# A relational GNN layer with a routed FFN on one core: the relation products as three products of rounded parts, x and LN2's rows kept in memory

## The chip, the core and the metric

One core of a Trainium2 chip runs the whole layer as one program. The metric is the device time of one execution in microseconds (us). The kernel is compared with the kernel before in executions on the same chip.

## What is computed

There are 3125 nodes with 256 features, 53125 edges sorted by destination, 16 relations and 8 experts. Cut to what matters:

```python
transformed = jnp.einsum('ni,rio->rno', h, weight)          # h = layernorm(x); weight [16, 256, 256]
msg = transformed[rel_type, src] * norm                      # [53125, 256]
x = x + jax.ops.segment_sum(msg, dst, num_segments=3125)
y = layernorm(x)
# FFN of y: two of eight experts, picked once for all tokens from mean(y) @ Wr + br
h = gelu(y @ W1[e] + b1[e]);  f = sum over the 2 experts of w_e * (h @ W2[e] + b2[e])
x = x + layer_norm(f + y, gamma, beta)
```

## The kernel before, in words

The kernel sums first and multiplies by the relation weights afterwards: for each node and relation it sums the normalised source rows times their edge weights, then multiplies these sums by the 16 weight matrices.

**Start.** x (25 tiles of 128 rows, on chip in the tile `x`) is normalised, and the rows `xn` are written to memory (`xn_d`). The first gather can start when all of them are stored. The edges' indices, keys and weights are turned into columns.

**The edge loop.** The 53125 edges are 416 tiles of 128, taken in 139 groups of three (`gr`). For each tile GpSimd (POOL) issues one indirect DMA (`gath<-xn_d,idx_col`, L439) that fetches 128 rows. It may run up to four groups ahead of VectorE (`lo_ready`). ScalarE rounds the weighted rows (`hi`, L577), VectorE takes the rest (`lo`, L858), and builds for the whole group a matrix of zeros and ones that sends each edge to its node and relation (`sel`, L852). TensorE adds `hi` and `lo` times `sel` into PSUM (L1201, 12 matmuls a group). VectorE adds the sum of the node that two groups share (`carry`, L868), and ScalarE copies the group's window from PSUM into the ring of sums (`evacuate`, L590; L589 as well where the window crosses the ring's end).

**The relation products.** For a tile of 128 nodes TensorE multiplies the ring's sums by `w`: 16 relations times two halves are 32 products of float32 operands, 128x128 by 128x256 (L1223). `plan()` lays up to six of these products behind each group's sums, once the tile's sums are complete, so a tile's 32 products are spread over five to six groups. Of the last two tiles, 44 products come after the last group. Then VectorE adds the result to the tile of x (L877), and the second layer norm follows in small steps over the next groups (L882 to L911, ScalarE's square root at L594). The result `xl` is transposed (L1232) and kept as `acc`.

**Route and FFN.** The mean of all tokens picks two experts. Their weights are split into rounded parts and rests, and each product of the FFN is three matmuls of such float32r parts (`split_product`, L1161 to L1163); together they are 1224 matmuls of 256 columns. `xl` and `x` are still on chip and are read again for the residual (L1094, L1117).

Each engine runs its instructions in program order, and waits for semaphores. SyncE (SP) issues the plain DMAs, also in order. The branch `If(general)` is a slow path for other edge lists and isn't taken here.

Of the kernel before, what the change touches and what calls it, by code (L numbers as in the profile page):

```python
# [13 lines left out]
P = 128  # L14
# [60 lines left out]
UNITS = N_RELS * KH  # L75
PER_GROUP = 6


def plan():

    at, out = 0, []
    for g in range(NGR):
        start = at
        while at < NT * UNITS and at - start < PER_GROUP and GROUPS_FOR[at // UNITS] < g + (at < UNITS):
            at += 1
        out.append((start, at))
    out.append((at, NT * UNITS))
    return out


PLAN = plan()
# [3 lines left out]

DONE_AT = [next(g for g in range(NGR + 1) if PLAN[g][1] >= (t + 1) * UNITS) for t in range(NT)]
assert all(TILES_BEFORE[g] == 0 or DONE_AT[TILES_BEFORE[g] - 1] <= g for g in range(NGR))

# [13 lines left out]
def gnn_ffn(nc, x_in, src_in, dst_in, rel_in, norm_in, w_in, wr_in, br_in, w1_in, b1_in, w2_in, b2_in,  # L112
            gamma_in, beta_in, out):

    xn_d = nc.dram_tensor("xn_d", [NT * P - OFF, D], F32, kind="Internal").ap()

# [3 lines left out]
    with ctx:  # L120
# [18 lines left out]
        x = sb("x", [P, NT, D])  # L139
        acc = sb("acc", [P, KH, ACOLS])  # L140
        r_xl = region(4 * 2 * NG * D)
        xl = at("xl", [P, 2 * NG, D], F32, r_xl)
        r_check = r_xl + 4 * 16 * D
# [3 lines left out]
        fl_row = at("fl_row", [1, 8, NGR + 1], F32, r_check + 4416)  # L147
# [4 lines left out]
        gamma = sb("gamma", [P, D])  # L152
        beta = sb("beta", [P, D])
# [48 lines left out]
        w = at("w", [P, N_RELS, KH, D], F32, r_w)  # L202
        g_hi = at("g_hi", [P, 2, NQ, TG], F32R, r_w)
        g_lo = at("g_lo", [P, 2, NQ, TG], F32R, r_w + 16384)

# [40 lines left out]
        fb_root = at("fb_root", [P, 3], F32, r_agg + 47712)  # L246

# [17 lines left out]
        consts_in, bc_in, w_here = sem("consts_in"), sem("bc_in"), sem("w_here")  # L265
# [54 lines left out]

        block = ctx.enter_context(nc.Block())
# [11 lines left out]
        def _(sp):  # L333
# [14 lines left out]
            for r in range(N_RELS):  # L348
                sp.dma_start(w[:, r, :, :], w_in[r].rearrange("(h p) o -> p h o", p=P)).then_inc(w_here, 16)
# [3 lines left out]
            sp.dma_start(gamma[:], gamma_in.unsqueeze(0).to_broadcast([P, D])).then_inc(bc_in, 16)  # L353
            sp.dma_start(beta[:], beta_in.unsqueeze(0).to_broadcast([P, D])).then_inc(bc_in, 16)


            sp.wait_ge(summed, NGR)
# [27 lines left out]
            with sp.Fori(1, NG // 2 - 1) as i:  # L385
                for b in range(2):
                    store_out(2 * i + b, b)
# [969 lines left out]
```

## Time and profile before

| | |
|---|---|
| median of 3 executions | 774.53 us (772.45 to 774.81) |
| profiled execution, its own time | 776.99 us |
| its span, first to last instruction | 775.1 us |
| mean granted TensorE clock | 0.986 |
| TensorE matmul busy | 710.9 us (92%) |
| VectorE busy | 500.4 us (65%) |
| ScalarE busy | 455.0 us (59%) |
| GpSimd busy | 488.8 us (63%) |

The profile is of one execution. The edge loop takes the stretch from about 31 to 578 us, the products left over take it to 600, routing to 611, and the FFN to the end. Busy time is the union of an engine's instructions; an engine that issues a DMA is counted for the instruction only. A float32 matmul of 256 columns shows as two records, so 1600 records at L1223 are 800 products.

### The profile page before, as it was taken

The numbers are of one execution on the slowest core, as the hardware profiler recorded it, in microseconds if no ns is written. First come the engines' busy times: TensorE is split into PE (matmuls) and PEld (weight loads), VectorE is DVE, ScalarE is ACT, GpSimd is POOL, SyncE is SP. The second block draws the span as 40 slices with busy tenths as digits, with TensorE's granted clock in tenths as the row PEclk, the third lists the DMA queues.
The fourth block names the chain that finished last, engine by engine and source line by source line (L and its number), as shares of the span: only waits on it lengthen the run. The fifth ranks groups of instructions, "written<-read, shape, count | busy, mean of one in ns | idle before, by whom it ended". The sixth has DMA issues, their size and how long they took to land.

```text
span 775.1 us, 14523 instructions
## 1 busy us (share of the span) xinstructions
PE 710.9 (92%) x4571; PEld 661.7 (85%) x4571; DVE 500.4 (65%) x1211; ACT 455.0 (59%) x916; POOL 488.8 (63%) x513
## 2 busy tenths in 40 slices
PE   1179899999999999999999999999999599999993
PEld 0179789999999998999999999999998499999993
DVE  5565667866766667666665766666641676766773
ACT  3465776676677657667666766766640764454450
POOL 5477777777777777777777777777720263353341
PEclk9999999999999999999999999999999699999997
DMA  8863333333333333333333333333325100000001
GB/s 259 287 198 101 104 106 105 103 96 103 103 103 99 103 103 106 103 103 103 103 102 103 103 103 103 104 103 101 103 62 197 57 1 25 27 14 27 27 14 34
DMA packets 38607, 75.57 MB, mean 97 GB/s; under 512 B 7966, under 2 KB 22766, under 8 KB 38538
## 3 DMA queue, kind: packets, MB, share of 16 engines
q0 software_dynamic: 19968, 54.55, 24.4%
q1 hardware_dynamic: 18058, 19.34, 7.7%
q10 hardware_dynamic: 512, 0.85, 0.4%
q8 instruction: 32, 0.52, 0.3%
q14 instruction: 37, 0.30, 0.1%
HBM read 68.30 MB, written 6.41 MB: 96 GB/s over the span
## 4 chain that ended last, share of the span: by engine, by line
PE 81%; DMA 6%; POOL 4%; issue 3%; DVE 3%; ACT 2%; ACTq 0%; SPq 0%; POOLq 0%; DVEq 0%
PE ps L1223 39%; PE ps L1201 22%; PE ps L1161 6%; PE ps L1163 6%; PE ps L1162 6%; DMA gath<-xn_d,idx_col 4%; POOL gath L439 3%; DMA x<-in_x_dram 2%; ACT xn L555 1%; PE ps L1232 1%; DVE lo L858 1%; ACT ring L590 0%; ACT hi L577 0%; DMA xn_d<-xn 0%; DVE sel L852 0%
## 5 line engine op out<-in xcount | busy, mean ns | idle before, releaser
L439 POOL DMA_INDIRECT gath<-xn_d,idx_col x416 | 411.1, 988 | 134.2 <-issue 115.2
L1223 PE MATMUL ps<-w,ring 128*128 128x256 f32 (+1 forms) x1600 | 367.4, 379 | 0.0
L1223 PEld LDWEIGHTS ps<-w,ring 128*128 128x128 f32 (+1 forms) x1600 | 294.3, 189 | 35.1
L577 ACT ACTIVATE hi<-gath,norm_col 128x256 fp32r<-128x256 f32 x416 | 190.5, 502 | 145.6 <-PE ps L1201 79.1
L1201 PE MATMUL ps<-sel,hi 128*128 128x176 f32 (+2 forms) x832 | 191.3, 312 | 23.1 <-DVE lo L858 15.3
L858 DVE SCALAR_TENSOR_TENSOR lo<-gath,norm_col,hi 128x256 fp32r<-128x256 f32 x416 | 184.5, 476 | 25.1 <-ACT hi L577 24.9
L1201 PE MATMUL ps<-sel,lo 128*128 128x176 f32 (+2 forms) x832 | 168.2, 284 | 0.0
L1201 PEld LDWEIGHTS ps<-sel,hi 128*128 128x128 f32 x832 | 137.3, 195 | 32.1 <-issue 15.3
L590 ACT ACTIVATE ring<-ps 128x896 f32 (+1 forms) x139 | 129.3, 930 | 18.3 <-issue 13.6
L852 DVE TENSOR_TENSOR sel<-iota,ps 128x816 fp32r<-128x816 f32 (+1 forms) x139 | 138.0, 993 | 0.7 <-issue 0.4
L868 DVE TENSOR_TENSOR ps<-ps,ring 128x32 f32<-128x32 f32 x138 | 29.8, 216 | 157.3 <-PE ps L1201 106.9
L1201 PEld LDWEIGHTS ps<-sel,lo 128*128 128x128 f32 x832 | 131.0, 195 | 0.0
L688 ACT ACTIVATE g<-ps,b1s 128x256 f32<-128x256 f32 x104 | 43.4, 468 | 63.9 <-PE ps L1163 59.6
L1084 DVE TENSOR_TENSOR g_lo<-g,g_hi 128x512 fp32r<-128x512 f32 x52 | 49.3, 970 | 25.6 <-ACT g_hi L694 25.6
L1161 PE MATMUL ps<-xs_hi,w_lo 128*128 128x256 f32 x208 | 60.2, 290 | 0.5 <-issue 0.5
L1162 PE MATMUL ps<-xs_lo,w_hi 128*128 128x256 f32 x208 | 59.9, 288 | 0.0
L1163 PE MATMUL ps<-xs_hi,w_hi 128*128 128x256 f32 x208 | 59.9, 288 | 0.0
L1161 PE MATMUL ps<-w_hi,g_lo 128*128 128x256 f32 x200 | 56.6, 283 | 0.0
L1162 PE MATMUL ps<-w_lo,g_hi 128*128 128x256 f32 x200 | 56.6, 283 | 0.0
L1163 PE MATMUL ps<-w_hi,g_hi 128*128 128x256 f32 x200 | 56.6, 283 | 0.0
L472 POOL TENSOR_TENSOR var_eps<-mv,eps 128x2 f32<-128x2 f32 (+1 forms) x13 | 2.5, 195 | 81.4 <-DVE mv L1103 81.4
L1161 PEld LDWEIGHTS ps<-xs_hi,w_lo 128*128 128x128 f32 x208 | 41.1, 198 | 0.9 <-issue 0.9
(152 smaller groups left out, 573.6 us busy)
## 6 DMA issues: line engine op xcount, KB each, us to landing
gath<-xn_d,idx_col POOLq DMA_INDIRECT x416, 2.8
w<-in_L_gnn_weight_dram SPq DMA_DIRECT2D x16, 256.0 KB, 5.5
w_all<-in_L_ffn_W_dram SPq DMA_DIRECT2D x8, 512.0 KB, 7.5
out_dram<-o SPq DMA_DIRECT2D x11, 256.0 KB, 2.1
x<-in_x_dram SPq DMA_DIRECT2D x2, 640.0 KB, 8.6
xn_d<-xn SPq DMA_DIRECT2D x2, 640.0 KB, 3.5
w_raw<-in_L_ffn_W_dram SPq DMA_DIRECT2D x2, 512.0 KB, 4.2
x<-in_x_dram SPq DMA_DIRECT2D x1, 768.0 KB, 8.4
```

Of the source, the lines that this page charges most:

```text
L439: nc.gpsimd.indirect_dma_start(out=gath[:, slot, :], out_offset=None, in_=xn_d, in_offset=bass.IndirectOffsetOnAxis(ap=idx_flat[:, j:j + 1 ...
L577: nc.scalar.activation(hi[:, j % (2 * GT), :], gath[:, j % (4 * GT), :], ACT.Copy, scale=norm_flat[:, j:j + 1]).then_inc(hi_ready, 1)
L590: nc.scalar.activation(agg[:, :, :, bass.ds(at0, n)], window, ACT.Copy).then_inc(evacuated, 1)
L688: last = nc.scalar.activation(g[:, u % 2, v, :], bank[u][:, v * TG:(v + 1) * TG], ACT.Gelu, bias=b1s[:, q:q + 1])
L852: V.tensor_tensor(sel[:, gr % 2, 0:n, :], iota[:].unsqueeze(1).to_broadcast([P, n, WK]), win_flat[:, GT * gr:GT * gr + n].unsqueeze(2).to_ ...
L858: V.scalar_tensor_tensor(out=lo[:, j % (2 * GT), :], in0=gath[:, j % (4 * GT), :], scalar=norm_flat[:, j:j + 1], in1=hi[:, j % (2 * GT), : ...
L1084: V.tensor_tensor(g_lo[:, b, 2 * u:2 * u + 2, :], g[:, u % 2, :, :], g_hi[:, b, 2 * u:2 * u + 2, :].bitcast(F32), ALU.subtract).then_inc(g ...
L1161: mm(out_ap, a_lo, b_hi, start=first, stop=False)
L1162: mm(out_ap, a_hi, b_lo, start=False, stop=False)
L1163: return mm(out_ap, a_hi, b_hi, start=False, stop=last)
L1201: done = mm(sums(gr)[:, h, cols], part[:, j % (2 * GT), h * P:(h + 1) * P], sel[:, gr % 2, i, 0:n], start=first and part is hi, stop=last ...
L1223: done = mm(bank[4 + t % 2][0:n, 0:D], agg[:, h, r, col:col + n], w[:, r, h, :], start=k == 0, stop=k == UNITS - 1)
```

## The change

**Products of rounded parts.** The 16 relations are cut into five chunks (3, 3, 3, 3 and 4 relations). A chunk of a tile needs its sums in two parts: ScalarE copies them rounded to float32r (`sum_hi`), VectorE subtracts that from the ring (`sum_lo`). The weights are split the same way once, in groups 1 to 5 (`w_hi` by ScalarE, `w_lo` by VectorE). TensorE then makes three float32r matmuls for each of the products: 18 for a chunk of three relations, 24 for one of four. One chunk goes with each group when its tile is complete; there are 125 chunks, of which 119 are inside the loop and six behind it. `sum_hi` and `sum_lo` have two buffers, so ScalarE waits for the chunk before the last one to be multiplied (`chunk_done`).

**Memory instead of chip.** The split parts need room. So `x` is no longer kept: each tile of x is loaded again from the input into `xt` (three buffers), and the sum and `xl` (two buffers) are written to memory, `x1_d` and `xl_d`. In the FFN, SP loads both again by groups of two tiles (`x1_g`, `xl_g`). gamma and beta are loaded after the edge loop. The load of all experts' W1 waits for the add of the tile before the last, and the load of W2 stands behind the stores and loads just named on SP's queue.

```diff
+CHUNKS = ((0, 3), (3, 6), (6, 9), (9, 12), (12, 16))
...
+            for c, (r0, r1) in enumerate(CHUNKS):
+                sp.dma_start(w[:, r0:r1, :, :], w_in[r0:r1].rearrange("r (h p) o -> p r h o", p=P)
+                             ).then_inc(w_here[c], 16)
...
+            for t in range(NT):
+                b = xt_of(t)
+                sp.wait_ge(x1_ready, t + 1)
+                sp.dma_start(x1_d[t * P:(t + 1) * P, :], xt[:, b, :]).then_inc(x1_stored[b], 16)
+                if t == late:
+                    load_w1()
+                sp.wait_ge(xl_ready, t + 1)
+                sp.dma_start(xl_d[t * P:(t + 1) * P, :], xl[:, t % 2, :]).then_inc(xl_stored[t % 2], 16)
+                if t + 2 < NT - 1:
+                    sp.wait_ge(x1_stored[b], 16 * (t // 2) + 16)
+                    sp.dma_start(xt[:, b, :], x_in[(t + 2) * P - OFF:(t + 3) * P - OFF, :]).then_inc(xt_here[b], 16)
...
+            def weights_hi(c):
+                r0, r1 = CHUNKS[c]
+                act.wait_ge(w_here[c], 16)
+                nc.scalar.activation(w_hi[:, r0:r1, :, :], w[:, r0:r1, :, :], ACT.Copy).then_inc(whi_ready, 1)
+
+            def sums_hi(i):
+                t, c = divmod(i, NC)
+                r0, r1 = CHUNKS[c]
+                if i >= 2:
+                    act.wait_ge(chunk_done, i - 1)
...
+                nc.scalar.activation(sum_hi[:, i % 2, :, 0:r1 - r0, 0:n], agg[:, :, r0:r1, col:col + n], ACT.Copy
+                                     ).then_inc(sumhi_ready, 1)
...
+            def weights_lo(c):
+                r0, r1 = CHUNKS[c]
+                dve.wait_ge(whi_ready, c + 1)
+                V.tensor_tensor(w_lo[:, r0:r1, :, :], w[:, r0:r1, :, :], w_hi[:, r0:r1, :, :].bitcast(F32), ALU.subtract
+                                ).then_inc(wlo_ready, 1)
+
+            def sums_lo(i):
+                t, c = divmod(i, NC)
+                r0, r1 = CHUNKS[c]
+                dve.wait_ge(sumhi_ready, i + 1)
+                col, n = t * P % RN, rows_of(t)
+                V.tensor_tensor(sum_lo[:, i % 2, :, 0:r1 - r0, 0:n], agg[:, :, r0:r1, col:col + n],
+                                sum_hi[:, i % 2, :, 0:r1 - r0, 0:n].bitcast(F32), ALU.subtract).then_inc(sumlo_ready, 1)
...
-                    done = mm(bank[4 + t % 2][0:n, 0:D], agg[:, h, r, col:col + n], w[:, r, h, :], start=k == 0,
-                              stop=k == UNITS - 1)
...
+                pe.wait_ge(sumlo_ready, i + 1)
+                for r in range(r0, r1):
+                    for h in range(KH):
+                        done = split_product(bank[b][0:n, 0:D], sum_hi[:, i % 2, h, r - r0, 0:n],
+                                             sum_lo[:, i % 2, h, r - r0, 0:n], w_hi[:, r, h, :], w_lo[:, r, h, :],
+                                             r == 0 and h == 0, r == N_RELS - 1 and h == KH - 1)
+                done.then_inc(chunk_done, 1)
```

VectorE's program in the loop, one group of before: `ps<-ps,ring` is the carry, `sel` opens the next group.

```order
L852 TENSOR_TENSOR sel<-iota,ps 128x816
L858 SCALAR_TENSOR_TENSOR lo<-gath,norm_col,hi 128x256 x3
L864 TENSOR_LOAD place_95
L864 ISA x2
L868 ISA
L868 TENSOR_TENSOR ps<-ps,ring 128x2x16
```

The same group of the changed kernel:

```order
L970 TENSOR_TENSOR sel<-iota,ps 128x816
L976 SCALAR_TENSOR_TENSOR lo<-gath,norm_col,hi 128x256 x3
L982 TENSOR_LOAD place_93
L982 ISA x2
L986 ISA
L986 TENSOR_TENSOR ps<-ps,ring 128x2x16
L1000 TENSOR_TENSOR sum_lo<-ring,sum_hi 128x2x384
```

One instruction of 768 elements a partition (1024 for the chunk of four relations) has come in behind the carry, and the next group's `sel` and `lo` stand behind it.

TensorE's program in the loop, the end of a group's sums and what follows, before:

```order
L1201 MATMUL ps<-sel,hi 128x272 x2
L1201 MATMUL ps<-sel,lo 128x272 x2
L1223 MATMUL ps<-w,ring 128x256 x6
L1201 MATMUL ps<-sel,hi 128x176 x2
L1201 MATMUL ps<-sel,lo 128x176 x2
```

And in the changed kernel; the last three rows come six times for a chunk of three relations:

```order
L1351 MATMUL ps<-sel,hi 128x272 x2
L1351 MATMUL ps<-sel,lo 128x272 x2
L1311 MATMUL ps<-w_hi,sum_lo 128x256
L1312 MATMUL ps<-w_lo,sum_hi 128x256
L1313 MATMUL ps<-w_hi,sum_hi 128x256
```

The six float32 products behind a group's sums have become 18 (or 24) float32r matmuls at the same place. GpSimd's 416 gathers keep their place and order.

## Rows read from the trace of the kernel before

**Rows 1.** Windows: stretch, its length, busy us (instructions) of each engine, clock, DMA share, GB/s

```profile
300.00:400.00 100.00, 100.00 (x613) 92.26 (x612) 67.19 (x170) 66.31 (x136) 76.44 (x78) 1.00 0.36 103
700.00:760.00 60.00, 60.00 (x502) 60.00 (x501) 39.96 (x79) 28.20 (x60) 22.88 (x24) 1.00 0.07 22
```

**Rows 2.** L439, GpSimd's gathers: ns min/median/max, first and last start, its waits

```profile
L439 POOL DMA_INDIRECT gath<-xn_d,idx_col x416: 942/947/1982, 30.6 to 567.2; - x139
  issue: 115.2, 378
```

**Rows 3.** Groups by line and form: busy us, mean ns of one, idle before

```profile
L439 POOL DMA_INDIRECT gath<-xn_d,idx_col x416 | 411.1, 988 | 134.2 <-issue 115.2 <-DVE lo L858 11.3 <-DMA xn_d<-xn 7.7
L858 DVE SCALAR_TENSOR_TENSOR lo<-gath,norm_col,hi 128x256 fp32r<-128x256 f32 x416 | 184.5, 476 | 25.1 <-ACT hi L577 24.9
L852 DVE TENSOR_TENSOR sel<-iota,ps 128x816 fp32r<-128x816 f32 x138 | 137.3, 995 | 0.7 <-issue 0.4
L1066 DVE TENSOR_TENSOR w_lo<-w_all,w_hi 128x512 fp32r<-128x512 f32 x4 | 2.6, 687 | 0.3 <-ACT w_hi L668 0.3
L590 ACT ACTIVATE ring<-ps 128x896 f32 x138 | 128.6, 932 | 15.8 <-issue 13.6 <-DVE ps L868 1.0
L577 ACT ACTIVATE hi<-gath,norm_col 128x256 fp32r<-128x256 f32 x416 | 190.5, 502 | 145.6 <-PE ps L1201 79.1 <-DMA gath<-xn_d,idx_col 64.3
L694 ACT ACTIVATE g_hi<-g 128x512 fp32r<-128x512 f32 x52 | 32.9, 632 | 2.5
L680 ACT ACTIVATE w_hi<-w_raw 128x1024 fp32r<-128x1024 f32 x2 | 2.1, 1044 | 0.0
```

**Rows 4.** Timeline, loop, GpSimd and VectorE: start us, us, instruction

```profile
138.04 0.48 DVE L858 SCALAR_TENSOR_TENSOR lo<-gath,norm_col,hi 128x256 fp32r<-128x256 f32 x1
138.11 1.23 POOL L439 DMA_INDIRECT gath<-xn_d,idx_col  x1 [0.30 <-issue]
139.52 0.29 DVE L826 TENSOR_TENSOR fl_row<-fl_row,w 1x139 f32<-1x139 f32 x1
139.65 0.99 POOL L439 DMA_INDIRECT gath<-xn_d,idx_col  x1 [0.31 <-issue]
...
315.31 1.00 DVE L852 TENSOR_TENSOR sel<-iota,ps 128x816 fp32r<-128x816 f32 x1
315.37 0.94 POOL L439 DMA_INDIRECT gath<-xn_d,idx_col  x1 [0.30 <-issue]
```

**Rows 5.** Critical chain, L1223 of two groups in a row: start, us, records

```profile
107.62 2.59 PE ps L1223 x12
111.60 2.59 PE ps L1223 x12
```

**Rows 6.** Timeline, end of the loop and the products behind it

```profile
578.68 7.93 PE L1223 MATMUL ps<-w,ring 128*128 128x256 f32 x36
...
579.33 0.74 ACT L590 ACTIVATE ring<-ps 128x640 f32 x1 [2.53 <-DVE ps L868]
...
586.67 13.98 PE L1223 MATMUL ps<-w,ring 128*117 128x256 f32 x64
...
609.14 0.40 SPq L372 DMA_DIRECT2D w_raw<-in_L_ffn_W_dram  x1
```

**Rows 7.** Timeline, FFN: a two-input VectorE form beside GpSimd's adds, then alone

```profile
658.48 1.31 POOL L479 TENSOR_TENSOR xl<-xl,b2c 128x512 f32 x1
658.53 3.52 DVE L1084 TENSOR_TENSOR g_lo<-g,g_hi 128x512 fp32r<-128x512 f32 x2 [1.62 <-ACT g_hi L694]
...
663.56 1.28 DVE L1084 TENSOR_TENSOR g_lo<-g,g_hi 128x512 fp32r<-128x512 f32 x2
```

**Rows 8.** DMA issues: queue, KB each, median us to landing

```profile
gath<-xn_d,idx_col POOLq DMA_INDIRECT x416, 2.8
out_dram<-o SPq DMA_DIRECT2D x11, 256.0 KB, 2.1
w_raw<-in_L_ffn_W_dram SPq DMA_DIRECT2D x2, 512.0 KB, 4.2
```

More of the change, by code:

```diff
@@ L82, in plan @@
     for g in range(NGR):
[L83 to L91, printed above, removed]
+        ready = at < N_CHUNKS and GROUPS_FOR[at // NC] < g
+        out.append(at if ready else None)
+        at += ready
+    return out, at
+CHUNK_WITH, N_INSIDE = plan()
+LAST_CHUNKS = N_CHUNKS - NC
+AHEAD = 2
+assert LAST_CHUNKS - 2 <= N_INSIDE <= LAST_CHUNKS
 FIRST_CHECK = 20
 CHECK_TILE = next(t for t in range(NT) if GROUPS_FOR[t] > FIRST_CHECK + 12)
-DONE_AT = [next(g for g in range(NGR + 1) if PLAN[g][1] >= (t + 1) * UNITS) for t in range(NT)]
-assert all(TILES_BEFORE[g] == 0 or DONE_AT[TILES_BEFORE[g] - 1] <= g for g in range(NGR))
+DONE_AT = [CHUNK_WITH.index(t * NC + NC - 1) if t * NC + NC <= N_INSIDE else NGR for t in range(NT)]
+assert all(TILES_BEFORE[g] == 0 or DONE_AT[TILES_BEFORE[g] - 1] <= g + 1 for g in range(NGR))
 XBLOCKS = ((0, 3), (3, 8), (8, 14), (14, 19), (19, 23), (23, NT))
@@ L202, in gnn_ffn @@
         w = at("w", [P, N_RELS, KH, D], F32, r_w)
+        w_lo = at("w_lo", [P, N_RELS, KH, D], F32R, r_w)
         g_hi = at("g_hi", [P, 2, NQ, TG], F32R, r_w)
         g_lo = at("g_lo", [P, 2, NQ, TG], F32R, r_w + 16384)
+        r_whi = region(32768)
+        x = at("x", [P, NT, D], F32, r_whi)
+        w_hi = at("w_hi", [P, N_RELS, KH, D], F32R, r_whi)
+        gamma = at("gamma", [P, D], F32, r_whi)
+        beta = at("beta", [P, D], F32, r_whi + 1024)
+        x1_g = at("x1_g", [P, 2, 2, D], F32, r_whi + 2048)
+        xl_g = at("xl_g", [P, 2, 2, D], F32, r_whi + 6144)
+        sum_hi = sb("sum_hi", [P, 2, KH, MOST, P], F32R)
+        sum_lo = sb("sum_lo", [P, 2, KH, MOST, P], F32R)
         r_agg = region(53248)
@@ L611, in _ @@
                     evacuate(gr - 2)
+                if 1 <= gr <= NC:
+                    weights_hi(gr - 1)
+                if CHUNK_WITH[gr] is not None:
+                    sums_hi(CHUNK_WITH[gr])
                 if gr == 3:
@@ L950, in _, with finish @@
             carry(NGR - 1)
-            for t in range(NT):
+            for i in range(N_INSIDE, LAST_CHUNKS):
+                sums_lo(i)
+            def finish(t):
                 if DONE_AT[t] + 2 >= NGR:
@@ L962, in _ @@
                     normalise(t)
+            for c in range(NC):
+                sums_lo(LAST_CHUNKS + c)
+                if c == AHEAD - 1:
+                    for t in range(NT - 1):
+                        finish(t)
+            finish(NT - 1)
             def reciprocal_root(t, var, ve, y, m):
@@ L1275, in _ @@
                     pe.wait_ge(fb_evac, t + 1)
-                    for u in range(UNITS):
-                        r, h = divmod(u, KH)
-                        last = mm(bank[0][:, 0:D], fb_agg[:, h, r, :], w[:, r, h, :], start=u == 0, stop=u == UNITS - 1)
+                    for r in range(N_RELS):
+                        for h in range(KH):
+                            for part in (w_lo, w_hi):
+                                last = mm(bank[0][:, 0:D], fb_agg[:, h, r, :], part[:, r, h, :].bitcast(F32),
+                                          start=r == 0 and h == 0 and part is w_lo,
+                                          stop=r == N_RELS - 1 and h == KH - 1 and part is w_hi)
                     last.then_inc(fb_transformed, 1)
```

221 lines of the change are left out of this document (144 added, 77 removed).

## The prediction

> **What bounds the kernel now.** I began with the windows by engine. In the middle of the edge loop TensorE is busy for all of 100 us [rows 1], so it looks like the only bound. The same row has 78 gathers on GpSimd, one each 1.28 us, 76.44 us busy. GpSimd counts as busy for the instruction alone, so I read its own rows next: a gather takes 0.947 us in the median, and ahead of 378 of the 416 the engine idles for "issue", 115.2 us or 0.305 each. Its waits for VectorE (`lo_ready`) are 11.3 us in all, over the 37 gathers that remain behind the first: 0.3 each, no more than that issue gap [rows 2, 3]. So GpSimd never stands still either: 0.947 + 0.305 = 1.25 us is the least that a gather costs, and from 30.6 to 567.2 us there are 415 such steps of 1.293 us on average. A group of three takes 3.88 us of GpSimd's time. TensorE's group is 3.98 us with six products (111.60 - 107.62) [rows 5], and about 3.85 on average, since every fifth or sixth group has fewer (100 us / 26 groups) [rows 1]. **Two engines bound the loop together**, within 1%; taking work from one of them leaves the other.
>
> The extra 0.04 us of a gather is a stall. The 416 take 411.1 us [rows 3], and 416 x 0.947 is 394.0: 17.1 us too many. The timeline shows where [rows 4]. The gather at 138.11 takes 1.23 us. A `lo` of VectorE (L858), whose two tile inputs both lie in SBUF, began just before it and ends at 138.52, 0.41 us into the gather; the excess is 0.28. At 139.65 a short TENSOR_TENSOR with two SBUF inputs ends 0.16 us into the gather, which takes 0.99: an excess of 0.04. Both fit "end of VectorE's instruction less 0.13 us". The `sel` at 315.31 also lies over a gather's start for a full 1.00 us, but one of its inputs is in PSUM, and that gather takes 0.94. So a gather that starts under a VectorE instruction with two SBUF inputs waits until that is done.
>
> The Trainium skill ("SBUF — State Buffer", Who interferes with whom) says that a VectorE instruction with two SBUF inputs contends with a GpSimd instruction that reads SBUF, and that the one that starts second is fully blocked; by that rule these rows agree, 0.28 and 0.04 us.
>
> **TensorE's part.** A float32 product costs 2.59 / 6 = 0.432 us [rows 5]. A float32r matmul of the same shape costs 60.00 / 502 = 0.1195 us in the FFN [rows 1]. A tile's 32 products go from 13.8 to 96 x 0.1195 = 11.5 us, 59 us less over 25 tiles. A group's other 12 matmuls take 3.98 - 2.59 = 1.39. There are 139 / 25 = 5.56 groups to a tile, so TensorE needs 1.39 + 11.5 / 5.56 = 3.45 us a group, below GpSimd's 3.88. In the loop none of the 59 us can be had beyond what GpSimd allows.
>
> **ScalarE's and VectorE's part.** ScalarE has 66.31 / 26 = 2.55 us of work a group, VectorE 67.19 / 26 = 2.58 [rows 1]. `sum_hi` of 768 elements lies between the copies of 512 (632 ns) and 1024 (1044 ns) [rows 3], 0.84 us, and 1.04 for four relations: 4.4 us a tile, 0.79 a group, 3.34 in all. For `sum_lo`, 512 elements cost 687 ns and 816 cost 995 [rows 3], 1.01 ns for each more: 0.945 and 1.20 us, 5.0 a tile, 0.90 a group, 3.48 in all. Both stay below 3.88. They wait for each other once a group, but `hi` may run two groups ahead and the gathers four, so I add nothing for that; the third rival says what it costs if the cover is gone.
>
> **GpSimd's part.** Its own program has the same gathers, but `sum_lo` and `w_lo` are VectorE instructions with two SBUF inputs, and long. If their place relative to a gather's start is any, one of duration L costs on average (L - 0.13)² / 2 divided by the step between gathers. For L858 that is 0.346² / 2 / 1.293 = 0.046 us, times 416 is 19.3; the trace has 17.1, so I keep a factor of 0.89. With a step of 1.37, which comes out of the sum below, `sum_lo` costs 0.216 us each and 0.372 with four relations. About 118 of them fall before the last gather: 95 x 0.216 + 23 x 0.372 = 29.1. The five `w_lo` are longer: 1536 elements are 1.73 us and 2048 are 2.24, which gives 4 x 0.83 + 1.45 = 4.8. L858's own stalls fall by 1 since the steps are longer. Together 33 us; the last gather starts at 600.2 instead of 567.2. The bounds are 0, if the new instructions never hold a gather up, and twice as much for `sum_lo`, if each of them meets a gather's start early (0.815 us at most).
>
> **The end of the loop.** Before, the last sums are done at about 578.6, and the leftover 44 products at 600.6 (586.67 + 13.98), 33.4 us after the last gather's start [rows 2, 6]. Afterwards TensorE no longer lags. The last gather lands after 2.8 us [rows 8], `hi` and `lo` take 0.50 and 0.48 [rows 3], the last matmuls 0.6: 4.4, and 5.5 with VectorE's other work ahead (4.4 to 7). Then carry and evacuation take until 1.5 us after the sums, as before (580.07) [rows 6], and `sum_hi` and `sum_lo` of the last tile's first chunk 1.8 more. Chunk 119 hides in that. Five chunks follow, 4 x 2.15 + 2.87 = 11.5, with some 0.8 for the second buffer of the last chunk, for the layer norm of the tile before, which stands ahead of the third chunk on VectorE, and for the new wait for `chunk_done` at a tile's end. That is 15.6, so 21.1 in place of 33.4: **12.3 us less**.
>
> **Memory traffic.** A tile's three transfers of 128 KB go in some 21 us, beside gathers that use 0.36 of the DMA engines [rows 1]. Every one has at least a group's time; I cost them at nothing. In the FFN two loads of 256 KB a group of two tiles take 2 us or so each, as the stores do [rows 8], of about 11.5 us (96 matmuls), beside a DMA share of 0.07 [rows 1]: nothing either. Between loop and FFN, SP has the last stores, two groups' loads, gamma and beta ahead of W2, which before was issued at once, at 609.14 [rows 6], and landed in 4.2 us [rows 8]. VectorE splits the second expert's W1 behind W2's first half, so a late W2 holds TensorE up. I add 1 us (0 to 4).
>
> **The sum.** 33 - 12.3 + 1 = +21.7 us. The profiled execution took 776.99 us, so 798.7; it is 2.5 above the median of 774.53, so **796 us**. Half or one and a half of the 29 us for `sum_lo` make 781 to 811.
>
> **Rivals.**
>
> 1. *The gathers aren't held up, and it gets faster.* Then 567.2 stays and 12.3 - 1 = 11.3 us are gained: 763 us. For it: `sum_lo` takes 0.945 of a step of 1.25, and follows the landing of its group's gathers by a nearly fixed time; if it always begins just behind a gather's start, it is over before the next. Against it: in one group of four or five ScalarE has a second window to copy (0.93 us) [rows 3], and layer norm steps come and go, so the place moves. It decides from 11.3 us of stall, 0.09 us a chunk, a third of my price. Chance 0.22. The same page and section of the Trainium skill tell of a probe in which `tensor_tensor` did not stall a DMA from GpSimd's queue, inferred to be because making descriptors needs the write interface only; by that rule this rival holds. The row at 139.65 speaks against it with 0.04 us, and in the FFN two `g_lo` of the same form take 3.52 us beside GpSimd's adds and 1.28 alone [rows 7].
>
> 2. *TensorE's clock falls.* Its share in the loop goes from 1.00 to 3.45 / 4.1 = 0.84, with a gap a group. At 1.2 GHz a group would need 6.9 us, 2.8 more; a tenth of the groups are 39 us: 835. Against it: the gaps are 0.6 us, and the granted clock is 1.00 [rows 1]. Chance 0.04.
>
> 3. *ScalarE and VectorE can't overlap.* `hi` 0.50, evacuation 0.93, `sum_hi` 0.84, `sum_lo` 0.95, `sel` 1.00, three `lo` 1.4 are 5.6 us in a row [rows 3]. If this chain bound one group in five, 28 x 1.4 (5.6 less 4.2) = 39 us, 835 again. Against it are the buffers named above. Chance 0.04.
>
> My forecast has 0.70. About 0.3% is what a measurement of this kernel can tell from no change, 2.3 us. Of rival 1 a little ends there: faster 0.21, same 0.04, slower 0.75. The range takes half of rival 1: 763 to 815, with the likeliest one's own at 781 to 811.
>
> **What would show it.** Gathers: a mean well above 988 ns, near 1.06 us, with the long ones under `sum_lo`; the last start near 600. TensorE with gaps before `sum_lo`'s chunks, busy 0.85 of the loop. From the last gather's start to the last product 21 us. If the gathers keep 988 ns, I am wrong and rival 1 is right; if GpSimd waits for `lo` for more than 0.3 us at a time, rival 3 is; if matmuls take double time in the loop, rival 2.

## The result, and the profile after

The changed kernel takes 805.73 us in the median of 4 executions (804.01 to 809.01), the kernel before 773.84 us (772.45 to 774.81). The ratio is 1.0413, with an interval of 1.0392 to 1.0434: slower by 4%, 32 us. The profiled execution took 804.01 us (span 802.2), 27 us more than that of before.

Where the 27 us lie is read from the first and last gather, the last matmul of the edges' sums, the last product, and the first matmuls of the routing and of the FFN:

| us | before | after | difference |
|---|---|---|---|
| start to first gather | 30.6 | 29.2 | -1.5 |
| first to last gather | 536.6 | 568.8 | **+32.2** |
| last gather to end of sums | 11.6 | 9.1 | -2.5 |
| sums to end of products | 21.8 | 18.5 | -3.3 |
| products to first routing matmul | 4.5 | 7.7 | **+3.2** |
| routing to first FFN matmul | 6.2 | 6.1 | 0 |
| FFN to the end | 163.8 | 162.9 | -0.9 |

So one stretch explains the sum: the stream of gathers. It answers to [rows 2, 3]; first the gathers by themselves (ns min/median/max, first and last start, then their waits), then the groups of the loop (busy us, mean ns of one, idle before).

```profile
L532 POOL DMA_INDIRECT gath<-xn_d,idx_col x416: 942/948/3668, 29.1 to 597.9; - x139
...
  issue: 106.6, 350
  DVE lo L976: 19.8, 65
```

```profile
L532 POOL DMA_INDIRECT gath<-xn_d,idx_col x416 | 443.8, 1067 | 134.3 <-issue 106.6 <-DVE lo L976 19.8 <-DMA xn_d<-xn 7.9
L976 DVE SCALAR_TENSOR_TENSOR lo<-gath,norm_col,hi 128x256 fp32r<-128x256 f32 x416 | 183.6, 476 | 13.6 <-ACT hi L670 13.3
L1000 DVE TENSOR_TENSOR sum_lo<-ring,sum_hi 128x768 fp32r<-128x768 f32 x96 | 91.7, 955 | 19.9 <-ACT sum_hi L700 19.8
L1000 DVE TENSOR_TENSOR sum_lo<-ring,sum_hi 128x1024 fp32r<-128x1024 f32 x24 | 29.4, 1225 | 7.0 <-ACT sum_hi L700 7.0
L700 ACT ACTIVATE sum_hi<-ring 128x768 fp32r<-128x768 f32 x96 | 80.4, 838 | 2.1
L1351 PE MATMUL ps<-sel,hi 128*128 128x176 f32 x278 | 59.3, 296 | 58.1 <-ACT ring L683 32.4 <-DVE lo L976 19.1 <-PE ps L1313 6.1
```

The median gather is what it was, 948 ns, and so is the idle time between gathers: 134.3 us against 134.2. GpSimd waits for nobody longer than before. It is the mean that moved, from 988 to 1067 ns: 32.7 us more inside the same 416 instructions, and some of them last up to 3.7 us. TensorE now waits, where it never did in [rows 1]:

```profile
300.00:400.00 100.00, 92.07 (x725) 86.70 (x724) 84.94 (x185) 81.46 (x152) 76.93 (x76) 1.00 0.41 120
```

It is busy for 92 of 100 us, with the clock still at 1.00 (2.4 GHz), and VectorE and ScalarE have risen from 67 to 85 and from 66 to 81 us. The chain that ended last says the same: of before it was "PE 81%", now it is

```profile
POOL 32%; PE 22%; issue 21%; DMA 8%; DVE 8%; ACT 7%; ACTq 1%; DVEq 0%; SPq 0%; POOLq 0%
```

Where a long gather comes from is seen in the timeline, which answers to [rows 4] (start us, us, instruction). First the last gather of the loop:

```profile
597.56 0.95 DVE L1000 TENSOR_TENSOR sum_lo<-ring,sum_hi 128x768 fp32r<-128x768 f32 x1
597.92 1.41 POOL L532 DMA_INDIRECT gath<-xn_d,idx_col  x1 [0.30 <-issue]
```

`sum_lo` ends at 598.51, 0.59 us into the gather, whose excess over 0.94 is 0.47: "end of VectorE's instruction less 0.13", to 0.01 us. The longest of all stands where the last `w_lo` meets the first `sum_lo`:

```profile
61.28 2.29 DVE L992 TENSOR_TENSOR w_lo<-w,w_hi 128x2048 fp32r<-128x2048 f32 x1
61.58 3.67 POOL L532 DMA_INDIRECT gath<-xn_d,idx_col  x1 [0.30 <-DVE lo L976]
63.48 0.95 DVE L1000 TENSOR_TENSOR sum_lo<-ring,sum_hi 128x768 fp32r<-128x768 f32 x1
```

Here the end that counts is that of the *second* instruction: 64.43 - 61.58 - 0.13 = 2.72, and the excess is 2.73. The two stand without a gap, and the gather was not let in between them. That is not the rule: in run 8, the same kernel again, the gather at this place (61.40) takes 2.84 us and waits for `w_lo` alone. Experiment 6 counts both kinds.

### The profile page after: what moved, and what is told of

Same layout as the page of the kernel before. It is cut to its first block, busy times and chain, and to the rows that moved or that the text cites. A ratio compares the mean times of both kernels' runs of the same rounds, so it can differ in the third digit from the quotient of the medians.

```text
span 802.2 us, 16576 instructions
## 1 busy us (share of the span) xinstructions
PE 690.3 (86%) x5371; PEld 659.0 (82%) x5371; DVE 611.4 (76%) x1341; ACT 553.7 (69%) x1046; POOL 517.5 (65%) x515
## 4 chain that ended last, share of the span: by engine, by line
POOL 32%; PE 22%; issue 21%; DMA 8%; DVE 8%; ACT 7%; ACTq 1%; DVEq 0%; SPq 0%; POOLq 0%
POOL gath L532 32%; PE ps L1311 7%; PE ps L1313 7%; PE ps L1312 7%; DMA gath<-xn_d,idx_col 6%; DVE lo L976 3%; ACT ring L683 2%; ACT sum_hi L700 2%; ACT hi L670 1%; DMA x<-in_x_dram 1%; ACT xn L648 1%; DVE sum_lo L1000 1%; PE ps L1351 1%; DVE stat L1016 1%; ACTq L676 0%
## 5 line engine op out<-in xcount | busy, mean ns | idle before, releaser
L532 POOL DMA_INDIRECT gath<-xn_d,idx_col x416 | 443.8, 1067 | 134.3 <-issue 106.6
L1311 PE MATMUL ps<-w_hi,sum_lo 128*128 128x256 f32 (+1 forms) x800 | 234.9, 294 | 10.7 <-DVE sum_lo L1000 8.7
L1351 PE MATMUL ps<-sel,hi 128*128 128x176 f32 (+2 forms) x832 | 178.4, 297 | 58.5 <-ACT ring L683 32.4
L1312 PE MATMUL ps<-w_lo,sum_hi 128*128 128x256 f32 (+1 forms) x800 | 227.4, 284 | 0.0
L1313 PE MATMUL ps<-w_hi,sum_hi 128*128 128x256 f32 (+1 forms) x800 | 227.3, 284 | 0.0
L1351 PEld LDWEIGHTS ps<-sel,hi 128*128 128x128 f32 x832 | 130.7, 197 | 72.4 <-ACT ring L683 40.6
L1311 PEld LDWEIGHTS ps<-w_hi,sum_lo 128*128 128x128 f32 (+1 forms) x800 | 153.6, 192 | 25.5 <-DVE sum_lo L1000 15.8
L1351 PE MATMUL ps<-sel,lo 128*128 128x176 f32 (+2 forms) x832 | 169.9, 286 | 0.0
L1312 PEld LDWEIGHTS ps<-w_lo,sum_hi 128*128 128x128 f32 (+1 forms) x800 | 153.8, 192 | 0.0
L1313 PEld LDWEIGHTS ps<-w_hi,sum_hi 128*128 128x128 f32 (+1 forms) x800 | 153.8, 192 | 0.0
L1000 DVE TENSOR_TENSOR sum_lo<-ring,sum_hi 128x768 fp32r<-128x768 f32 (+3 forms) x125 | 125.8, 1006 | 32.6 <-ACT sum_hi L700 32.6
L683 ACT ACTIVATE ring<-ps 128x896 f32 (+1 forms) x139 | 129.9, 935 | 22.4 <-issue 16.9
L1351 PEld LDWEIGHTS ps<-sel,lo 128*128 128x128 f32 x832 | 132.9, 198 | 0.0
L700 ACT ACTIVATE sum_hi<-ring 128x768 fp32r<-128x768 f32 (+3 forms) x125 | 109.8, 878 | 7.6 <-PE ps L1313 5.5
L986 DVE TENSOR_TENSOR ps<-ps,ring 128x32 f32<-128x32 f32 x138 | 29.7, 215 | 50.5 <-ACT ring L683 46.3
L573 POOL TENSOR_TENSOR xl_g<-xl_g,b2c 128x512 f32<-128x512 f32 (+1 forms) x13 | 16.7, 1288 | 79.1 <-DMA x_g<-x_d 77.5
```

Source lines behind the costliest of these rows:

```text
L532: nc.gpsimd.indirect_dma_start(out=gath[:, slot, :], out_offset=None, in_=xn_d, in_offset=bass.IndirectOffsetOnAxis(ap=idx_flat[:, j:j + 1 ...
L683: nc.scalar.activation(agg[:, :, :, bass.ds(at0, n)], window, ACT.Copy).then_inc(evacuated, 1)
L700: nc.scalar.activation(sum_hi[:, i % 2, :, 0:r1 - r0, 0:n], agg[:, :, r0:r1, col:col + n], ACT.Copy).then_inc(sumhi_ready, 1)
L1000: V.tensor_tensor(sum_lo[:, i % 2, :, 0:r1 - r0, 0:n], agg[:, :, r0:r1, col:col + n], sum_hi[:, i % 2, :, 0:r1 - r0, 0:n].bitcast(F32), AL ...
L1311: mm(out_ap, a_lo, b_hi, start=first, stop=False)
L1312: mm(out_ap, a_hi, b_lo, start=False, stop=False)
```

## Experiments

Runs 1 to 4 and 6 to 9 change one statement each, or add one (8 is the changed kernel unchanged), 10 changes two, and 5, 11 and 12 take the split parts out of every engine's program. In the edits shown, `...` stands for what is left out. Each ratio is taken against the kernel before on the same chip. The last column is what the 416 gathers take beyond 416 times their median of 0.946 to 0.950 us (before: 411.1 us less 394.0; in runs 2 and 7, whose median is itself lengthened, beyond 416 times 0.948).

| run | us (range) | ratio (interval) | first to last gather | gathers, mean ns | beyond |
|---|---|---|---|---|---|
| before | 773.84 | 1 | 536.6 | 988 | 17.1 |
| after | 805.73 | 1.0413 | 568.8 | 1067 | 49.4 |
| 1: `sum_lo` from PSUM | 780.24 (778.44 to 782.50) | 1.0079 (1.0049 to 1.0110) | 542.7 | 1003 | 22.4 |
| 2: before and a two-SBUF instruction | 796.13 (794.00 to 798.31) | 1.0284 (1.0252 to 1.0316) | 557.8 | 1039 | 38 |
| 3: the same with one input in PSUM | 777.08 (775.66 to 779.93) | 1.0040 (1.0018 to 1.0061) | 536.6 | 988 | 17.6 |
| 4: before with half the products | 757.18 (756.96 to 759.39) | 0.9786 (0.9762 to 0.9811) | 533.4 | 981 | 13 |
| 5: memory part alone | 789.49 (788.82 to 790.13) | 1.0192 (1.0175 to 1.0210) | 540.6 | 980 | 14 |
| 6: `sum_lo` in pieces | 810.46 (807.30 to 812.86) | 1.0476 (1.0449 to 1.0504) | 570.7 | 1070 | 50 |
| 7: short branch | 820.83 (816.91 to 824.34) | 1.0615 (1.0571 to 1.0659) | 579.5 | 1091 | 60 |
| 8: after, again | 806.48 (802.16 to 813.34) | 1.0427 (1.0360 to 1.0495) | 569.8 | 1070 | 50 |
| 9: short branch, again | 805.99 (801.42 to 807.66) | 1.0405 (1.0362 to 1.0447) | 567.5 | 1062 | 47 |
| 10: `sum_lo` and `w_lo` from PSUM | 777.44 (775.69 to 780.35) | 1.0041 (1.0020 to 1.0061) | 541.1 | 988 | 17.6 |
| 11: memory alone, no wait | 779.51 (777.98 to 781.39) | 1.0064 (1.0046 to 1.0083) | 536.8 | 989 | 17.8 |
| 12: 11 with W2 first | 774.11 (773.22 to 777.06) | 1.0001 (0.9987 to 1.0016) | 535.8 | 986 | 16.3 |

### 1 to 3: what lengthens a gather

**1.** In the changed kernel, the second input of `sum_lo` is read from PSUM. What is subtracted is then a row of bank 7 and not the rounded sums; everything else stays.

```diff
-                V.tensor_tensor(sum_lo[...], agg[:, :, r0:r1, col:col + n], sum_hi[...].bitcast(F32), ALU.subtract
+                other = bank[7][:, 0:n].unsqueeze(1).unsqueeze(1).to_broadcast([P, KH, r1 - r0, n])
+                V.tensor_tensor(sum_lo[...], agg[:, :, r0:r1, col:col + n], other, ALU.subtract
```

> The changed kernel, with sum_lo's second operand read from a bank of PSUM in place of sum_hi (same shape, same place; the rests of the sums are then not the right ones). If VectorE's instructions with two SBUF inputs hold the gathers up, sum_lo's share of it is gone: mean gather about 1.00 us against 1.067, last gather starts 22 to 30 us earlier (568 to 576), time about 778 to 784 us against 805.7. If the gathers are slowed by something else (more DMA traffic, more semaphores, a busier VectorE), gathers stay near 1.067 and the time stays within 3 us of 805.7.

**2 and 3.** The kernel before, with one VectorE instruction of 640 elements added to each group from the fifth on. In 2 both inputs lie in SBUF, in 3 the second lies in PSUM. The result of the instruction isn't used (each one also waits for the one before it, which has long been done). Below, the first statement is that of 2, the second that of 3.

```diff
+                V.tensor_tensor(spare[:], ws[:, 0:5, :], ws[:, 5:10, :], ALU.subtract).then_inc(extra_done, 1)
+                V.tensor_tensor(spare[:], ws[:, 0:5, :], bank[7][:, 0:P].unsqueeze(1).to_broadcast([P, 5, P]),
+                                ALU.subtract).then_inc(extra_done, 1)
```

> The kernel before, with one unused VectorE subtraction of 640 elements a partition per group from group 5 on, both inputs in SBUF. Nothing else of the change is there. If its place and its two SBUF inputs matter: by the price of the prediction (0.82 - 0.13)^2 / 2 / 1.35 x 0.89 = 0.157 us each, 134 of them, 21 us later at the last gather; TensorE's lag at the loop's end takes some 4 of that back: 790 us, range 784 to 797. If the change's memory traffic or ScalarE's part is the cause, it stays within 3 us of 774.

> The same as e2_before_two_sbuf, but the subtraction's second input is in PSUM. It takes VectorE as long. If only the second SBUF input matters: gathers at 0.99 us, time within 3 us of 774. If a busier VectorE is what costs, it is as slow as e2_before_two_sbuf.

With 1 the time falls by 25 us, and 27.0 us leave the gathers (49.4 to 22.4). VectorE's instruction lasts as long as before and stands at the same place; only the address of one input is another. 2 and 3 show the same from the other side, 0.82 and 0.81 us an instruction: the one costs 22.3 us, the other 3.3. Timelines of 1 and of 2 and 3, a gather that starts under the instruction:

```profile
302.36 1.22 DVE L1001 TENSOR_TENSOR sum_lo<-ring,ps 128x1024 fp32r<-128x1024 f32 x1 [0.19 <-ACT sum_hi L700]
302.56 0.95 POOL L532 DMA_INDIRECT gath<-xn_d,idx_col  x1 [0.30 <-issue]
```

```profile
306.23 0.82 DVE L923 TENSOR_TENSOR spare<-w 128x640 bf16<-128x640 f32 x1
306.60 1.27 POOL L440 DMA_INDIRECT gath<-xn_d,idx_col  x1 [0.30 <-issue]
```

```profile
309.06 0.81 DVE L923 TENSOR_TENSOR spare<-w,ps 128x640 bf16<-128x640 f32 x1
309.41 0.95 POOL L440 DMA_INDIRECT gath<-xn_d,idx_col  x1 [0.30 <-issue]
```

With both inputs in SBUF the excess is 307.05 - 306.60 - 0.13 = 0.32, as measured (1.27 - 0.95). With one in PSUM there is none, in two kernels. Over the whole trace of 2 it is the same: 79 gathers start under such an instruction and more than 0.13 us before its end. For 78 the excess is that end less 0.13 us, to 0.01 us; the other starts 0.03 us behind the instruction's start and isn't held. In 3 there are 54 such gathers, and none is longer for it.

Only the gather waits. Of the 96 `sum_lo` of 768 elements in the changed kernel, 81 start while a gather runs; they last 0.954 us on average, the other 15 last 0.962.

### 4: does GpSimd bound the loop as well?

The kernel before, without the products of the second half of the features but a tile's last one: 25 x 15 = 375 of 800 products are left out.

```diff
+                    if h == 1 and k != UNITS - 1:
+                        continue
```

> The kernel before with only about half of the relation products (the second half of the features is left out of the relation products, but for a tile's last one). TensorE then needs about 2.7 us a group. If GpSimd bounds the loop as well, the last gather still starts at 560 to 568 us, and only what lies behind it shrinks, by 9.5 us of leftover products and some 5 of lag: about 759 us. If TensorE alone bounds the loop, it shrinks by 1.2 us a group, 160 us.

TensorE waits in the loop for 112 us now, and the last gather still starts at 561.6 instead of 567.2. Of the 19.9 us between the two profiled spans, 14.3 lie behind the last gather. With nearly half of its product work gone, the stream of gathers is 3.2 us shorter: the gathers bound the loop too, at less than 1% below what it took before. Even these 3.2 us aren't waits for TensorE. In the kernel before, no idle time between two gathers is over 0.31 us, so GpSimd never stood for TensorE; what fell is the gathers' own time beyond 416 medians, from 17.1 to 13 us. TensorE kept pace there, with a lag; it holds the stream up only when it gets slower, as in run 5. TensorE's wait (us in total, times, longest):

```profile
PE ps L1201 <- ACT ring L590: 111.6, 110, 3.3
```

### 5, 11 and 12: what the memory part costs

**5.** The changed kernel with the 800 float32 products of before in its chunks (6 or 8 at a time); no parts of the sums or weights are made. The whole computation is done.

```diff
-                        done = split_product(bank[b][0:n, 0:D], sum_hi[...], sum_lo[...], w_hi[...], w_lo[...], ...)
+                        done = mm(bank[b][0:n, 0:D], agg[:, h, r, col:col + n], w[:, r, h, :], ...)
```

> The changed kernel's memory part alone: x and xl in memory, the chunks and their places as in the changed kernel, but the products are the float32 ones of before straight from the ring; no sum_hi, sum_lo, w_hi, w_lo. If the memory part costs nothing in the loop: gathers at 0.99 us, last gather at 563 to 570, time 774 to 779 (the longer stall between the mean and the logits, 3.4 us, may be there). If the transfers of 128 KB and their semaphores are what slows the gathers, the last gather starts near 598 and the time is near 800.

It took 10.5 us more than the upper end. The gathers' own time is not the reason (980 ns). TensorE lagged: GpSimd stood idle for 141.6 us instead of 134.2, for up to 2.4 us at a time, and the last sums ended 20.1 us after the last gather instead of 11.6. Its waits (us in total, times, longest) had a line that before has not:

```profile
PE ps L1337 <- PE ps L1360: 6.1, 20, 0.3
```

That is the changed kernel's wait for its own chunk at the end of each tile. **11** takes it away; the tile's last product signals by itself.

```diff
-                done.then_inc(chunk_done, 1)
-                if c == NC - 1:
-                    pe.wait_ge(chunk_done, i + 1)
-                    pe.sem_inc(transformed, 1)
+                if c == NC - 1:
+                    done.then_inc(transformed, 1)
```

> The changed kernel with the 800 float32 products of before in its chunks, as in the memory-alone kernel (789.5 us), without TensorE's wait for its own chunk at the end of each tile; the last product of a tile signals ScalarE and VectorE by itself. The trace of that kernel has 6.1 us of this wait over 20 tiles, and TensorE has no reserve in the loop, so each is lost: 783.5 us (781 to 786). If TensorE had reserve there, nothing changes: 789.5.

A gain of 10 us, below the expected range. By the two profiles, the stretch from the first gather to the end of the sums is 10.8 us shorter, where the waits were 6.1; the other 4.7 I can't name. A stall of 3.6 us ahead of the routing's first matmul went, and 5.3 us came in the FFN (168.5 instead of 163.2), which is a wait of TensorE:

```profile
PE ps L1297 <- DVE w_lo L1202: 3.0, 1, 3.0
```

`w_lo` of the second expert's W1 stands on VectorE behind the scaling of W2's first half, and W2's load took 6.7 us to land. **12** is kernel 11 with that load ahead of the rows' and gamma's:

```diff
-            load_group(0, 0, 2)
-            sp.dma_start(gamma[:], gamma_in.unsqueeze(0).to_broadcast([P, D])).then_inc(bc_in, 16)
-            sp.dma_start(beta[:], beta_in.unsqueeze(0).to_broadcast([P, D])).then_inc(bc_in, 16)
-            load_group(1, 1, 2)
 
             sp.wait_ge(idx_ready, 1)
...
                 sp.dma_start(b2_pair[0:1, k, :], b2_in[bass.ds(e, 1), :]).then_inc(b2_got, 16)
+            load_group(0, 0, 2)
+            sp.dma_start(gamma[:], gamma_in.unsqueeze(0).to_broadcast([P, D])).then_inc(bc_in, 16)
+            sp.dma_start(beta[:], beta_in.unsqueeze(0).to_broadcast([P, D])).then_inc(bc_in, 16)
+            load_group(1, 1, 2)
```

> The memory-alone kernel without the wait (779.5 us), with the loads of gamma, beta and the first two groups' rows behind W2's loads on SP's queue instead of ahead of them; the whole computation is done. There TensorE waited 3.0 us for W2's rest in the FFN, which took 168.5 us from its first matmul, against 163.8 before. If W2's load landing late, beside those six loads, is the cause, that wait goes, the FFN takes 164 us again, and the whole 775 us (773 to 777), no longer to be told from before. If the wait comes from something else, such as the loads of W1 or the gathers' traffic, the time stays at 779 us. If the loads of the rows are now late instead, GpSimd's adds and the FFN's first output wait, and it is 780 us or more.

The time is that of before, 1.0001. SP's queue in the timeline, first of 11 and then of 12:

```profile
608.89 0.47 SPq L446 DMA_DIRECT2D x_g<-x_d  x1
610.18 0.39 SPq L459 DMA_DIRECT2D w_raw<-in_L_ffn_W_dram  x1
```

```profile
608.26 0.41 SPq L455 DMA_DIRECT2D w_raw<-in_L_ffn_W_dram  x1
...
611.11 0.39 SPq L446 DMA_DIRECT2D xl_g<-xl_d  x1
```

And the DMA issues of W2 (count, KB each, median us to landing), 11 and 12:

```profile
w_raw<-in_L_ffn_W_dram SPq DMA_DIRECT2D x2, 512.0 KB, 6.7
```

```profile
w_raw<-in_L_ffn_W_dram SPq DMA_DIRECT2D x2, 512.0 KB, 4.2
```

So x and `xl` in memory cost nothing in the loop (536.8 and 535.8 us from first to last gather, 536.6 before), and some 5 us behind it, if W2's load runs beside the six others; with W2 first they cost nothing at all. Of these 5 us the two profiles show 3.5 in the FFN (168.5 and 164.9).

### 6: would shorter instructions help?

`sum_lo` as one instruction for each relation, 256 elements and 0.42 us, three or four in a row. The same computation.

```diff
+                for r in range(r0, r1):
+                    last = V.tensor_tensor(sum_lo[:, i % 2, :, r - r0, 0:n], agg[:, :, r, col:col + n], ...)
```

> The changed kernel, with sum_lo in three (or four) instructions of 256 elements, one for each relation, at the same place. A gather that starts under one waits for that one only: (0.476 - 0.13)^2 / 2 three times is 0.18 against 0.33 us^2 for one of 0.945. By the square law sum_lo's part of the stall falls from about 27 to 15 us: last gather 12 us earlier, time about 794 us (790 to 799). If the gathers are slowed in proportion to VectorE's two-input time, pieces take no less of it, and the time stays at 803 to 808.

Missed by 16 us: the gathers are as slow as in the first measurement of whole ones. The timeline has two kinds of gather under the pieces:

```profile
200.19 1.43 DVE L1001 TENSOR_TENSOR sum_lo<-ring,sum_hi 128x256 fp32r<-128x256 f32 x4
200.48 1.95 POOL L532 DMA_INDIRECT gath<-xn_d,idx_col  x1 [0.30 <-DVE lo L976]
```

```profile
225.34 1.44 DVE L1001 TENSOR_TENSOR sum_lo<-ring,sum_hi 128x256 fp32r<-128x256 f32 x4
225.42 1.16 POOL L532 DMA_INDIRECT gath<-xn_d,idx_col  x1 [0.30 <-DVE lo L976]
```

The first gather waits for all four pieces: 201.62 - 200.48 - 0.13 = 1.01, and the excess is 1.00. The second waits for the first piece alone, which ends at 225.76: 225.76 - 225.42 - 0.13 = 0.21, as measured (1.16 - 0.95), though three more follow without a gap. In the whole trace 53 gathers start under a piece with another one directly behind it. 26 waited for their own piece only, as the expectation has it, 3 didn't wait, and 24 waited until the end of the last piece, one of them longer still. All 24 start at the seam between two pieces: from 0.14 us before the one ends to 0.03 us after the next begins. Why a gather isn't let in there is not shown. They cost 15.6 us more than their own pieces would have, and that is what the expected 12 us were lost to.

The same holds of other instructions in a row. In the kernel before, 52 gathers start under a `lo` with another directly behind it: none waited longer than for its own, and 11 not at all. In the changed kernel 84 gathers start under a two-SBUF instruction with another directly behind it: 80 waited for their own, 2 for none and 2 longer; one of these is the gather at 61.58. It starts 0.3 us into an instruction of 2.29, and so not at a seam, and in run 1 there are 7 of 65 that waited on. What decides whether a gather is let in between two such instructions stays open.

### 7 to 9: the stall ahead of the routing, and how much measurements differ

In the changed kernel TensorE's first matmul of the routing comes 3.2 us late, put down to "issue". VectorE's `mean`, for which it should wait, ended at 629.71.

```profile
629.51 0.20 DVE L1182 TENSOR_REDUCE mean<-mean_sum 128x2 f32<-128x50 f32 x1 [1.19 <-ACT acc L711]
633.17 0.25 PE L1447 MATMUL ps<-wr,mean 128*1 128x8 f32 x4 [4.36 <-issue]
```

Ahead of it stands the slow-path branch, which isn't taken; the change made it longer. **7** halves its product loop (which never runs here).

```diff
-                            for part in (w_lo, w_hi):
-                                last = mm(bank[0][:, 0:D], fb_agg[:, h, r, :], part[:, r, h, :].bitcast(F32), ...)
+                            last = mm(bank[0][:, 0:D], fb_agg[:, h, r, :], w_hi[:, r, h, :].bitcast(F32), ...)
```

> The changed kernel, with 32 matmuls in place of 64 in TensorE's branch that is not taken (in that branch the rests of the weights are left out). If TensorE's wait of 4.4 us between the mean and the logits is the fetch of instructions behind a longer jump, it falls to 1 us or less and the time by 3 to 4 us, to 802. If it comes from the DMAs that SP issues at that time, it stays.

The stall went (1.6 us from the last transposes to this matmul instead of 4.8), but the whole took 821 us. So 8 and 9 ran the changed kernel and this one side by side, on another chip.

> The changed kernel as it is, a second time, on the same chip as the short-branch kernel below. Theory that a chip, or the place of the buffers in it, sets how the gathers and VectorE's instructions fall together: on this chip the gathers average 1080 to 1091 ns as with the short branch, and the time is 815 to 821 us. Rival, that the edit of the branch itself moved the timing: 1067 ns and 804 to 809 us, as in the first measurement of this kernel. The stall ahead of the logits stays at 4.8 us in both.

> The short-branch kernel a second time (32 instead of 64 matmuls in the branch that is not taken). If its first result (821 us, gathers 1091 ns, FFN 168.2 us) belongs to the kernel, it repeats within 3 us, 12 to 15 us above the run beside it. If it belongs to the chip of that measurement, it is 3 us below the run beside it, the stall alone.

Both take 806 us. The 821 belong to that measurement, not to the kernel, and the kernel before took 774.47 us beside it, as always. Run 6 was measured together with 7, on the same chip. Against those 821 us its 810 are 10 us less, near the 12 that were expected, and its gathers take 50 us beyond their median where those of 7 take 60; against the 806 of the other measurements it gains nothing. So whether pieces are worth anything in time stays open. Whether it was the chip or the hour that made the difference stays open too.

Without its stall, 9 gains nothing, since the FFN takes 168.6 us instead of 163.9. The wait is the one of 11, now in the changed kernel:

```profile
642.58 1.29 DVE L1216 TENSOR_TENSOR w_lo<-w_all,w_hi 128x512 fp32r<-128x512 f32 x2
643.33 0.58 PE L1311 MATMUL ps<-xs_hi,w_lo 128*128 128x256 f32 x1 [3.49 <-DVE w_lo L1216]
```

In the changed kernel as it is, the stall delays the routing, W2's load is issued 5.1 us behind the first of the six others instead of 3.7 (it lands in 4.6 us, in 9 in 7.4), and the wait doesn't show.

### 10: both parts from PSUM

As 1, with the second input of the five `w_lo` from PSUM too (so the weights' rests aren't the rests either).

> The changed kernel with the second input of sum_lo and of the five w_lo read from PSUM, so that neither holds the remainder any more; nothing else differs. The kernel with sum_lo's alone took 780.2 us. If the w_lo hold gathers up by 4.8 us, as the prediction has it, this takes 775.5 us (773.5 to 778). If the early stretch is longer for another reason, such as ScalarE's copies of the weights, it stays at 780.

The 4.8 us that `w_lo` were to cost are there: 22.4 less 17.6. The first 30 gathers take 38.3 us, as before (38.7), and 44.5 in run 1. The time falls by only 2.8, because GpSimd now waits longer for `lo`: 138.7 us idle instead of 134.4, with waits of up to 2.2 us.

## Why the prediction came out as it did

It gave 796 us, range 763 to 815, with 0.75 for slower, for a kernel that takes 805.7. The main mechanism held; one term behind it was mis-sized, and one loss it did not have.

- **Two engines bound the loop; TensorE's 59 us give nothing there.** Shown: run 4 takes 375 products away and gains 3.2 us between the gathers, and runs 1 and 10 have the cheap products without the hold-ups and are not faster than before.
- **A gather that starts under a VectorE instruction with two SBUF inputs waits for its end.** Shown by 1, 2 and 3. Its price was 33 us, and the stream grew by 32.2; by parts `sum_lo` was put at 29.1 and took 27.0, `w_lo` 4.8 and 4.8, and L858 -1 and about 0. The assumption that the place of the instruction is any was good on the average of 125, though a single measurement (run 7) lies 10 us off. What it lacked is that a gather can be held on through the next such instruction where two stand in a row: seldom in the kernels with whole ones, and in run 6 at nearly every seam. A sign of it stood in [rows 2], a gather of 1982 ns, more than one `lo` can cause: the gather at 156.31 waited for the end of three, with `mv` and `half_ve` between them. For the whole `sum_lo` that hardly mattered; the expectation of run 6 fell by it.
- **The end of the loop, "12.3 us less"**: the step that failed. It was 5.8 less. *From the last gather to the sums* I had 5.5, and it took 9.1. I counted `hi` and `lo` after the landing, with "VectorE's other work ahead" of 1 us. The gather landed at about 600.8, but ScalarE had the group before to copy (0.95) and `sum_hi` (0.83), and VectorE carry, `sum_lo` and `sel`, so the last `lo` ended at 605.3. *From the sums to the last product* I had 15.6, and it took 18.5. I let chunk 119 hide in the 3.3 us until the first parts of the last tile were made. In fact the chunk behind the last sums (118) and chunk 119, with its four relations, both come first on TensorE, and the last tile's products begin 5.8 us after the sums:

```profile
606.91 0.38 PE L1311 MATMUL ps<-w_hi,sum_lo 128*128 128x256 f32 x1
...
612.75 0.35 PE L1311 MATMUL ps<-w_hi,sum_lo 128*117 128x256 f32 x1 [0.30 <-PE ps L1313]
```

- **Between loop and FFN, "+1 us (0 to 4)" for a late W2**: the measured loss is 3.2 us, but it is another one, TensorE's stall behind the branch. The late W2 is real (9 and 11 show 3.5 and 3.0 us of waiting), and hidden by that stall in the changed kernel. I had the mechanism of one and met the price of the other.
- **Memory traffic at nothing in the loop**: shown by 11 and 12.
- **The FFN** takes 0.9 us less, which the prediction put at nothing, and the first gather comes 1.5 us earlier, of which it says nothing. Run 8, the same kernel again, has 163.9 us in the FFN and its first gather at 29.7, so neither is more than the kernel's own spread.
- **TensorE's share of the loop**, forecast as 0.85 among the signs, is 0.92 in the window. ScalarE's and VectorE's 3.34 and 3.48 us a group came out: 81 and 85 us of 100, at 3.95 us a group. I haven't taken TensorE's difference apart.
- **Profiled execution and median.** The working came to 798.7 against the profiled 804.0, and I took 2.5 off for the median. The profiled execution of the changed kernel was the fastest of its four, 1.7 us under their median, so the two steps differ by 4 us for no reason in the kernel.
- **Rivals.** The first (gathers aren't held up) fell. The Trainium skill ("SBUF — State Buffer", Who interferes with whom) tells of a probe in which `tensor_tensor` didn't stall a DMA; for these gathers 27 us in run 1 speak against that. By its other rule there, two SBUF inputs contend with a GpSimd instruction that reads SBUF, and the one that starts second is fully blocked. These traces agree where the gather is second, and differ where it is first: VectorE's `sum_lo` isn't longer then (0.954 against 0.962 us). What rival 1 promised can be read from run 10: even then it is 777 us and not 763. The end of the loop gave 5.4 of the 12.3 us, the stall takes 3.2, and the third rival some 4. The second (the clock) fell: 1.00 in the window. The third is there in small: in 10, with the hold-ups gone, the chain of ScalarE and VectorE costs 4 us of waiting; as long as the gathers are slow it hides behind them.

## What to carry to other kernels

Before work is moved to VectorE beside gathers issued by GpSimd, look where its inputs lie: with two in SBUF each such instruction lengthens the gather that starts under it, and the price is about (duration - 0.13 us)² / 2 over the step between gathers. That holds on average over many gathers, with no fixed place of the one to the other. Don't count on pieces without a gap: half of the gathers waited for one piece only, but nearly all of those at a seam waited for all the rest. Reading one input from PSUM took the price away. When an engine is busy for 100% of a stretch, look whether a second one has a chain of the same length, in which idle time counts too (here 0.30 us between gathers), before its saved work is counted. And when data is moved from chip to memory, the bytes may be free while the order of the queue is not: put the load that is waited for first.

## What the runs showed that I had not expected

- A stall of 3.2 us at the first TensorE instruction behind a branch that isn't taken. It is in the changed kernel and in runs 1, 5, 6, 8 and 10, and not in before, 2, 3, 4, 7, 9, 11 and 12. A shorter branch takes it away (4.9 to 1.5 us, 8 against 9), but so does run 11, whose branch is that of run 5 and which only has fewer instructions ahead of it. So the length of the branch alone doesn't decide; the place of the code seems to, which I have not tested by itself. The profile calls this wait "issue", but the branch instruction itself has a duration. In the changed kernel and in run 9:

```profile
L1409 PEldq COMPARE_BRANCH  x1: 3762/3762/3762, 629.2 to 629.2; - x1
```

```profile
L1409 PEldq COMPARE_BRANCH  x1: 447/447/447, 627.8 to 627.8; - x1
```

  It lasts 3.57 to 3.93 us in the six traces with the stall, and 0.36 to 0.45 us in the eight without.

  The Trainium skill ("Runtime: NRT & Kernel Launch", Instruction fetch mechanics) says that instructions are fetched in blocks, and that a jump whose target is outside the pages held has to wait for a fetch. These runs agree with that as far as they go: in the six traces with the stall, a packet of 16 KB of an instruction queue starts 1.0 to 1.4 us behind the branch's start and inside it, and in the eight others the same queue's next packet starts only after the branch has ended. The branch ends 1.4 us after that packet is through, in all six; no run takes the packet away alone, so that the branch waits for it is likely and not shown.
- Taking a wait away uncovers the next: 3.4 us of stall gone in 9, and 4.7 us come back in the FFN, 3.5 as a wait for `w_lo` and about 1 because TensorE, idle for 3.5 us, starts again behind it at the lower of its two clock levels: the granted clock is 0.50 (1.2 GHz) from 643.3 to 645 and 1.00 from 647 on, and 13 matmuls stand 0.21 us apart instead of 0.12.
- A wait of an engine for its own last result, 0.3 us, cost between 6.1 us (the waits themselves) and 10.8 us (the whole stretch, of which 4.7 are unnamed) over 20 tiles on an engine that has no reserve (5 against 11). In the changed kernel the same waits are 6.1 us too (the row of L1351 above), on a TensorE that has 8 us of gaps in 100.
- The same kernel can differ by 15 us (1.8%) between two measurements (7 and 9), while the kernel beside it stays within 0.1%. The difference lies in the gathers (mean 1091 against 1062 ns); that it comes from how the two engines' instructions fall together is my reading, and not shown.
